# Attention scores on one Trainium2 core: from the whole TensorE array to its two halves of 64 rows, with maxima over two banks and weight loads on SyncE

## The chip, the core and the metric

The kernel runs on one core of one Trainium2 chip. The metric is the device time in microseconds, the median of three runs. TensorE (PE) multiplies, VectorE (DVE), ScalarE (ACT) and GpSimd (POOL) do the rest, and SyncE (SP) only issues transfers.

## The reference

A transformer block over x of 4 x 512 tokens, width 256: layer norm, then differential attention, plus a mixture of experts on the same normed rows (8 experts of three layers, the best two per token).

```
q1, k1, q2, k2, v = split(xn @ Wqkv)      # 16 heads; q and k of 8 per head, v of 16
A1 = softmax(causal(q1 k1^T / sqrt(8))) v
A2 = softmax(causal(q2 k2^T / sqrt(8))) v
diff = A1 - lam * A2;  diff = (1 - LAMBDA_INIT) * diff / rms(diff)
out = x + (diff over the heads) @ Wproj + experts(xn)
```

## The kernel before

All is in one function, with the order of each engine written by hand and semaphores between them. First x is normed and turned, and q, k and v are computed for each of the four batches. q and k are split into three bf16 parts each, and the parts are stacked (48 rows of products for a head) in two scratch tensors in memory.

Attention follows in 32 units. A unit is four heads of a batch with one of the two softmaxes; two units one behind the other (r even, then r odd in `unit_loop`) are the two softmaxes of the same heads. Each engine runs `unit_loop`, a loop over four units whose last round is written out. For a unit:

- `load` (L429) on SyncE brings the stacks: heads 0 and 1 on rows 0 to 47 of `q_ring` and `k_ring`, heads 2 and 3 on rows 48 to 95, zeros elsewhere, so that one matmul of the whole array gives one head.
- `scores` (L1158), A in the order below: queries by keys, 11 groups (`A_GROUPS`) of up to 512 columns of a bank, each head followed by a matmul that adds the causal mask. VectorE takes the maxima of each group (`maxima`, L906) and splits them into three bf16 parts (`max_part`, four small steps).
- `turn_max` (L1238), m: four transposes of the parts; ScalarE copies them to `mT` (`copy_mT`, L759), and SyncE puts them by DMA under the queries as rows 125 to 127 (`put_max`, L443), against rows of -1 in `k_ring`.
- `scores_T` (L1203), B: keys by queries, the maxima taken off by those rows, again 11 groups. ScalarE takes the exponential (L805) into `pt`, and GpSimd zeroes what lies behind the diagonal (L626), one mask for each of four key blocks.
- `values` (L1217), V: one for each key block, four heads in four column quarters of the array, f32. ScalarE copies the sum to `outT` (`copy_outT`, L764).
- `turn_rows` (L1229), o: the output is turned; VectorE divides by the row sums (`normalize`, L1042). For r even GpSimd then forms the difference of the two softmaxes and its squares (`difference`, L595). GpSimd also scatters routing slots (`scatter_slots`, L585), ahead of mask r % 2, and copies v for the next heads at r odd (L635).

What sets the order on TensorE is a string. In the step of a unit, B and V belong to that unit, except the last three B, which are the next unit's, m belongs to the next unit, A to the one after it, and o to the unit before:

```
ORDER = "AABABABmBABoBBAAVABVAABABVBV"
B_AHEAD = 3
A_BANKS, B_BANKS = (bank[0], bank[1], bank[7]), (bank[2], bank[3], bank[5])
V_BANKS = (bank[4], bank[6])
```

ScalarE issues the loads of expert weights in `load_weights` (L772), one in three units of four. After the units come the norms of the differences (the square root at L812, ScalarE's last `copy_outT` at L813), the output projection, and the experts in 39 tiles (L1332, L1355).

## Time and profile before

| | us |
|---|---|
| median of three runs | 743.61 (743.26 to 744.35) |
| profiled execution, span from first to last instruction | 742.2 |
| what lies around the span, against the median | 1.4 |
| TensorE, VectorE, ScalarE, GpSimd busy | 679.7, 408.6, 348.3, 347.0 |
| before attention, the units, norms and projection, experts | 95, 298, 27, 322 |

The profile is of one execution of its own, whose span is taken as its time. Engines appear as PE, PEld (weight loads), DVE, ACT, POOL and SP. A row of a timeline gives start, duration, engine, line, instruction, out<-in and the shapes; x8 means eight instructions of the kind in a row, from the start of the first to the end of the last. Matmuls overlap: their duration holds the way through the array, and the distance of two starts is what one costs. "Idle before" names what the engine waited for.

### The profile page before, as it was taken

What the parts mean: (1) busy time and instruction counts of PE and PEld (TensorE: products, weight loads), DVE (VectorE), ACT (ScalarE), POOL (GpSimd) and SP (SyncE); (2) the same over time, 40 slices, a digit from 0 to 9 for tenths busy, and PEclk for the clock granted to TensorE, in tenths of its full rate; (3) what the DMA queues carried; (4) which work ended last, traced back from release to release, by engine and by line L of the source; (5) the groups of instructions that cost most, each with busy time, mean ns of one, the idle gap of its engine ahead of it and who ended that gap; (6) DMA issues with size and microseconds to landing.
All of it is one profiled execution on the core that took longest, in us unless ns stands there. A gap on an engine that the chain in (4) does not pass through costs nothing.

```text
span 742.2 us, 18185 instructions
## 1 busy us (share of the span) xinstructions
PE 679.7 (92%) x5378; PEld 490.8 (66%) x5411; DVE 408.6 (55%) x874; ACT 348.3 (47%) x830; POOL 347.0 (47%) x554
## 2 busy tenths in 40 slices
PE   0999579999999999999986899999999999999991
PEld 0555345555555555555533799999999999999990
DVE  5676888888888888888847522332223322233210
ACT  0332257766666666666673142333333433334330
POOL 9343045555555555555566324344443444444421
PEclk9999889999999999999998999999999999999997
DMA  5469622313132313232117611212212122121124
GB/s 174 159 220 314 197 80 61 100 58 100 58 100 58 100 58 96 63 88 70 56 41 255 231 28 30 35 28 42 35 29 35 28 42 35 28 35 28 35 24 127
DMA packets 55997, 62.79 MB, mean 85 GB/s; under 512 B 7191, under 2 KB 48247, under 8 KB 55942
## 3 DMA queue, kind: packets, MB, share of 16 engines
q1 hardware_dynamic: 40662, 41.33, 17.5%
q0 software_dynamic: 8704, 10.37, 8.7%
q10 hardware_dynamic: 6608, 10.81, 4.7%
q8 instruction: 11, 0.18, 0.1%
q14 instruction: 12, 0.10, 0.0%
HBM read 39.84 MB, written 24.33 MB: 86 GB/s over the span
## 4 chain that ended last, share of the span: by engine, by line
PE 84%; DVE 7%; DMA 3%; issue 2%; ACT 2%; SPq 1%; POOL 0%; DVEq 0%; ACTq 0%; POOLq 0%
PE bank L1332 28%; PE bank L1224 11%; PE bank L1167 11%; PE bank L1355 10%; PE bank L1211 9%; PE bank L1169 4%; PE bank L1181 3%; PE bank L1234 2%; PE bank L1311 2%; PE bank L1243 1%; DVE mx L911 1%; PE bank L1325 1%; PE bank L1353 1%; DMA sums<-d_all,idx 1%; DVE big L882 1%
## 5 line engine op out<-in xcount | busy, mean ns | idle before, releaser
L911 DVE TENSOR_REDUCE mx<-bank 128x1 f32<-128x384 f32 (+3 forms) x352 | 207.7, 636 | 42.8 <-PE bank L1169 41.3
L805 ACT ACTIVATE shared<-bank 128x512 f32<-128x512 f32 (+1 forms) x352 | 180.2, 553 | 86.0 <-PE bank L1211 48.5
L840 ACT ACTIVATE d_all<-bank,b12T 128x128 f32<-128x128 f32 x312 | 89.1, 369 | 151.0 <-PE bank L1332 151.0
L1332 PE MATMUL bank<-d_all,x_all 128*128 128x128 f32 x1248 | 145.7, 275 | 0.1
L1332 PEld LDWEIGHTS bank<-d_all,x_all 128*128 128x128 f32 x1248 | 142.4, 192 | 0.4 <-ACT d_all L840 0.4
L1167 PE MATMUL bank<-shared,big 125*128 125x384 bf16 (+3 forms) x512 | 129.1, 303 | 9.9 <-DVE mx L911 8.1
L626 POOL TENSOR_SCALAR_AFFINE_SELECT shared<-shared 128x512 f32<-128x512 f32 x128 | 80.8, 639 | 93.7 <-ACT shared L805 92.7
L1111 DVE COPY d_all<-bank 128x256 f32<-128x256 f32 x39 | 16.6, 425 | 174.5 <-PE bank L1325 174.5
L1211 PE MATMUL bank<-big,shared 128*128 128x256 bf16 (+3 forms) x480 | 110.3, 297 | 1.4 <-ACT shared L805 0.9
L1169 PE MATMUL bank<-causal,identb 128*128 128x128 bf16 x512 | 98.7, 221 | 0.0
L1167 PEld LDWEIGHTS bank<-shared,big 125*128 125x128 bf16 x512 | 49.4, 98 | 70.3 <-DVE mx L911 60.5
L1224 PE MATMUL bank<-shared,vbuf 128*32 128x512 f32 (+3 forms) x1024 | 95.1, 444 | 0.8 <-POOL shared L626 0.8
L673 POOL DMA_INDIRECT sums<-d_all,idx x39 | 64.4, 1652 | 45.5 <-ACT d_all L847 24.0
L1355 PE MATMUL bank<-shared,d_all 128*128 x312 | 77.8, 392 | 0.0
L1211 PEld LDWEIGHTS bank<-big,shared 128*128 128x128 bf16 x512 | 45.7, 98 | 40.5 <-ACT shared L805 16.5
L662 POOL DMA_INDIRECT xg<-xn_rows,idx x39 | 50.9, 1304 | 32.6 <-POOL idx L659 31.4
L1117 DVE COPY x_all<-big 128x2048 f32 x39 | 47.6, 1224 | 30.3 <-PE bank L1332 30.0
L1355 PEld LDWEIGHTS bank<-shared,d_all 128*128 128x128 f32 x312 | 56.1, 189 | 10.7
L1169 PEld LDWEIGHTS bank<-causal,identb 128*128 128x128 bf16 x512 | 50.6, 99 | 9.8 <-issue 1.4
L591 POOL DMA_INDIRECT slot_rows<-pair_now,at_now x32 | 31.9, 998 | 25.5 <-POOL pair_now L588 23.8
L1332 PE MATMUL bank<-d_all,outT 128*128 128x128 f32 x320 | 40.2, 280 | 1.5 <-DVE outT L1117 1.5
L1332 PEld LDWEIGHTS bank<-d_all,outT 128*128 128x128 f32 x320 | 38.4, 196 | 1.7 <-DVE d_all L1111 1.7
(161 smaller groups left out, 683.7 us busy)
## 6 DMA issues: line engine op xcount, KB each, us to landing
big<-in_L_ffn_W ACTq DMA_DIRECT2D x16, 512.0 KB, 3.7
big<-q_stack SPq DMA_DIRECT2D x64, 96.0 KB, 2.2
shared<-k_stack SPq DMA_DIRECT2D x64, 96.0 KB, 2.2
shared<-in_L_ffn_W SPq DMA_DIRECT2D x8, 512.0 KB, 8.1
q_stack<-big SPq DMA_DIRECT2D x8, 384.0 KB, 3.1
k_stack<-big SPq DMA_DIRECT2D x8, 384.0 KB, 3.3
x_all<-in_L_attn_x SPq DMA_DIRECT2D x4, 512.0 KB, 9.1
q_stack<-big SPq DMA_DIRECT2D x8, 256.0 KB, 3.2
```

The lines of the kernel that those rows point to most:

```text
L626: pool.affine_select(out=diag, in_=diag, compare_op=ALU.is_ge, fill=0.0, base=0, pattern=[[0, 4], [1, P]], channel_multiplier=-1).then_inc ...
L662: pool.indirect_dma_start(out=xg[:, q, :], out_offset=None, in_=xn_rows, in_offset=bass.IndirectOffsetOnAxis(ap=idx[:, q, :], axis=0)).the ...
L673: pool.indirect_dma_start(out=sums, out_offset=bass.IndirectOffsetOnAxis(ap=idx[:, 2, :], axis=0), in_=ybuf[:, q, :], in_offset=None, comp ...
L805: act.activation(pt[kb][:, h0:h0 + heads, :], src, ACT.Exp, scale=SCALE).then_inc(exp_done, 2 if last and n == M_AT - 1 else 1)
L840: ins = act.activation(hT[layer][:, q, c, :], bank[2 * layer + q][:, c * P:(c + 1) * P], ACT.Gelu, bias=b12T[:, bass.ds((layer * NE + e) * ...
L911: dve.tensor_reduce(mx[:, r % 2, h0:h0 + heads, t], src, X, ALU.max).then_inc(s_read, 2 if first and n == O_AT - 1 else 1)
L1167: pe.matmul(o, q_ring[0:MAX_AT, r, h0 + c, t * P:(t + 1) * P], k_ring[0:MAX_AT, r, (h0 + c) % 2, 0:w], start=True, stop=False)
L1169: mm = pe.matmul(o[:, t * P:(t + 1) * P], identb[:, :], causal[:, :], start=False, stop=True)
L1211: mm = pe.matmul(B_BANKS[n % 3][:, c * w:(c + 1) * w], k_ring[:, r, (h0 + c) % 2, kb * P:(kb + 1) * P], q_ring[:, r, h0 + c, kb * P:T], st ...
L1224: mm = pe.matmul(V_BANKS[r % 2][32 * hh:32 * hh + 32, kb * P:T], v_unit[:, r // 2, kb, hh, :], pt[kb][:, hh, :], start=(kb == 0), stop=(kb ...
L1332: mm = pe.matmul(o[:, c * P:(c + 1) * P], w[:, k * H + c * P:k * H + (c + 1) * P], rows[:, k, :], start=(k == 0), stop=(k == chunks - 1))
L1355: mm = pe.matmul(y, hT[1][:, q, k, :], w3_sb[:, bass.ds((e * HC + k) * D, D)], start=False, stop=(k == HC - 1))
```

## The change

The stacks of heads 0 and 1 stay on rows 0 to 47, those of heads 2 and 3 move to rows 64 to 111. A matmul of 48 rows now takes one half of the array's rows, and heads c and c + 2 are issued one behind the other, one on each half, into the two banks of a pair.

- A has 6 groups of 2 x 1 or 2 x 2 heads for 11. The causal mask is two matmuls for each half and group (128 columns, then the 64 further ones, for all heads of the group at once) for one per head. There are two pairs of banks (`pair_of`) for three single banks. One VectorE instruction takes the maxima over both banks of a pair.
- The maxima have two bf16 parts for three, so two small steps for four; m is one transpose with 32 rows of output for four with 12. SyncE puts the parts under the queries of either half, two transfers for one.
- B has 6 groups for 11, each over two of three banks in turn, with one exponential for each bank: 12 for 11.
- V has one bank for two; `copy_outT` follows in the same step, before the last exponentials, and o turns it in the next.
- `load_weights` goes from ScalarE to SyncE, behind `put_max` and `load`, which change places.
- The fills of the rings are gone; constants for the masks (`unit64`, `behind`) and a fill of `outT` are new. q and k use banks 4 and 5, v 6 and 7, before the units.

```diff
-        ORDER = "AABABABmBABoBBAAVABVAABABVBV"
-        OUT_AT = 3
+        ORDER = "ABmVABAVoBAVBAVBAB"
         B_AHEAD = 3
+        M_WITH = 3
+        OUT_AT = 1
...
-        A_BANKS, B_BANKS = (bank[0], bank[1], bank[7]), (bank[2], bank[3], bank[5])
-        V_BANKS = (bank[4], bank[6])
+        B_BANKS, V_BANK = bank[4:7], bank[7]
...
+        def pair_of(r, n):
+            return pairs_ps[(r + n + 1) % 2]
...
             def put_max(i, r):
 
-                sp.wait_ge(exp_done, NS * (4 * i + r) + M_AT + 1 + 3)
-                sp.dma_start(q_ring[MAX_AT:P, r, :, :], mT[:, r % 2, :]).then_inc(max_rows[r], 16)
+                sp.wait_ge(mT_ready, 4 * i + r + 1)
+                for s in range(2):
+                    sp.dma_start(q_ring[64 * s + MAX_AT:64 * s + ROWS, r, :, :],
+                                 mT[4 * KB * s:4 * KB * (s + 1), r % 2, :]).then_inc(max_rows[r], 16)
...
             def step(i, r, tail):
+                if not (tail and r == 3):
+                    put_max(i + (r + 1) // 4, (r + 1) % 4)
                 if not (tail and r > 0):
                     load(i + (r + 3) // 4, (r + 3) % 4)
-                if not (tail and r == 3):
-                    put_max(i + (r + 1) // 4, (r + 1) % 4)
+                load_weights(i, r)
...
             def copy_outT(i, r):
 
-                act.wait_ge(pv_done, KB * (4 * i + r) + KB)
-                act.activation(outT[:, (r + 1) % 2, :], V_BANKS[(r + 1) % 2][:, :], ACT.Copy).then_inc(outT_ready, 1)
...
+                act.wait_ge(pv_done, KB * (4 * i + r + 1) + KB)
+                act.activation(outT[:, r % 2, :], V_BANK[:, :], ACT.Copy).then_inc(outT_ready, 1)
+
+            def exponents(i, r, g):
+                kb, c0, heads, w = B_GROUPS[g]
+                act.wait_ge(st_ps, NG * (4 * i + r) + g + 1)
...
+                for h in range(2):
+                    src = B_BANKS[(2 * g + h) % 3][:, 0:w * heads].rearrange("p (c n) -> p c n", c=heads)
+                    act.activation(pt[kb][:, 2 * h + c0:2 * h + c0 + heads, :], src, ACT.Exp, scale=SCALE
+                                   ).then_inc(exp_done, 1)
...
             act.activation(rms[:, 0:B - 1, :], ssq_b[:, 0:B - 1], ACT.Sqrt).then_inc(rms_ready, 1)
-            copy_outT(UNITS // 4, 0)
...
-                src = A_BANKS[n % 3][:, 0:w * heads].rearrange("p (h n) -> p h n", h=heads)
-                dve.tensor_reduce(mx[:, r % 2, h0:h0 + heads, t], src, X, ALU.max
+                src = pair_of(r, n)[:, :, 0:w * heads].rearrange("p s (c n) -> p s c n", c=heads)
+                dve.tensor_reduce(mx[:, r % 2, :, c0:c0 + heads, t], src, X, ALU.max
                                   ).then_inc(s_read, 2 if first and n == O_AT - 1 else 1)
...
                 for c in range(heads):
-                    o = A_BANKS[n % 3][:, c * w:(c + 1) * w]
-                    pe.matmul(o, q_ring[0:MAX_AT, r, h0 + c, t * P:(t + 1) * P],
-                              k_ring[0:MAX_AT, r, (h0 + c) % 2, 0:w], start=True, stop=False)
-                    mm = pe.matmul(o[:, t * P:(t + 1) * P], identb[:, :], causal[:, :], start=False, stop=True)
+                    for s in range(2):
+                        pe.matmul(pair[:, s, c * w:(c + 1) * w], q_ring[own[s], r, c0 + c, t * P:(t + 1) * P],
+                                  k_ring[own[s], r, c0 + c, 0:w], start=(c == 0), stop=False,
+                                  skip_group_check=True)
+                for k, width in enumerate((P, 64)):
+                    for s in range(2):
+                        o = pair[:, s, 0:heads * w].rearrange("p (c n) -> p c n", c=heads)
+                        mm = pe.matmul(o[:, :, t * P + 64 * k:(t + 1) * P], unit64[halves[s], k, :],
+                                       behind[halves[s], 0:width].unsqueeze(1).to_broadcast([64, heads, width]),
+                                       start=False, stop=True, skip_group_check=True)
...
-                pe.wait_ge(exp_done, NS * (4 * i + r + 1) + n + 1)
+                pe.wait_ge(exp_done, 2 * (NG * (4 * i + r) + g + 1))
                 for c in range(heads):
-                    mm = pe.matmul(B_BANKS[n % 3][:, c * w:(c + 1) * w],
-                                   k_ring[:, r, (h0 + c) % 2, kb * P:(kb + 1) * P],
-                                   q_ring[:, r, h0 + c, kb * P:T], start=True, stop=True)
...
+                    for s in range(2):
+                        rows = slice(64 * s, 64 * s + ROWS)
+                        mm = pe.matmul(B_BANKS[(2 * g + s) % 3][:, c * w:(c + 1) * w],
+                                       k_ring[rows, r, c0 + c, kb * P:(kb + 1) * P],
+                                       q_ring[rows, r, c0 + c, kb * P:T], start=True, stop=True)
+                mm.then_inc(st_ps, 1)
```

How the order moves, first on TensorE. Before, around the turn of the maxima in a step (L1167 and L1169 are A, L1211 is B, L1243 is m, L1234 is o):

```order
L1211 MATMUL bank<-big,shared 128x384
L1241 REGISTER_ALU
L1243 MATMUL bank<-identb,mparts 12x128 x4
L1209 REGISTER_ALU
L1211 MATMUL bank<-big,shared 128x384
L1164 REGISTER_ALU
L1167 MATMUL bank<-shared,big 128x384
L1169 MATMUL bank<-causal,identb 128x128
L1209 REGISTER_ALU
L1211 MATMUL bank<-big,shared 128x384
L1232 REGISTER_ALU
L1234 MATMUL bank<-ident,outT 128x128 x4
```

Now, from the start of a step (L1179 and L1185 are A, L1230 is B, L1259 is m, L1242 is V):

```order
L1173 ISA
L1179 MATMUL pair<-big 128x128 x4
L1185 MATMUL pair<-behind,unit 128x256 x2
L1185 MATMUL pair<-behind,unit 128x2x64 x2
L1226 ISA
L1230 MATMUL bank<-big 128x384 x2
L1259 MATMUL bank<-identb,mparts 32x128
L1240 ISA
L1242 MATMUL bank<-shared,vbuf 32x512 x4
L1173 REGISTER_ALU
L1179 MATMUL pair<-big 128x256 x4
```

The maxima are turned right behind A0 and the fourth B of a unit, and its first V stands at once behind them, ahead of the next A.

On SyncE, one step before (L439 and L441 are `load`, L446 `put_max`):

```order
L432 ISA
L439 ISA
L439 DMA big<-q_stack 48x2x512
L441 DMA shared<-k_stack 48x2x512
L439 ISA
L439 DMA big<-q_stack 48x2x512
L441 DMA shared<-k_stack 48x2x512
L445 ISA
L446 DMA big<-mT 3x4x512
```

And now (L460 is `put_max`, L453 and L454 `load`, L476 `load_weights`):

```order
L458 REGISTER_ALU
L460 DMA big<-mT 2x8x128 x2
L446 ISA
L453 ISA
L453 DMA big<-q_stack 48x2x512
L454 DMA big<-k_stack 48x2x512
L453 ISA
L453 DMA big<-q_stack 48x2x512
L454 DMA big<-k_stack 48x2x512
L476 ISA
L476 DMA big<-in_L_ffn_W 128x2x512
```

The maxima go first, in two transfers; the loads and the expert weights follow them.

## Rows read from the trace of the kernel before

**Rows 1.** The page: the span, and busy us (share of the span).
```profile
span 742.2 us, 18185 instructions
...
PE 679.7 (92%) x5378; PEld 490.8 (66%) x5411; DVE 408.6 (55%) x874; ACT 348.3 (47%) x830; POOL 347.0 (47%) x554
```
**Rows 2.** Windows, one unit: stretch, length, busy us per engine, clock, DMA share, GB/s.
```profile
213.87:223.29 9.42, 9.37 (x92) 4.97 (x96) 7.92 (x19) 6.62 (x15) 5.71 (x13) 1.00 0.32 99
```
**Rows 3.** Timeline of TensorE in that unit: start us, us, engine, line.
```profile
213.81 1.06 PE L1224 MATMUL bank<-shared,vbuf 128*32 128x512 f32 x8
214.80 0.39 PE L1167 MATMUL bank<-shared,big 125*128 125x512 bf16 x1
...
218.12 0.39 PE L1211 MATMUL bank<-big,shared 128*128 128x512 bf16 x1
218.44 0.43 PE L1224 MATMUL bank<-shared,vbuf 128*32 128x128 f32 x8
...
221.75 0.66 PE L1234 MATMUL bank<-ident,outT 128*128 128x128 f32 x4
222.24 0.60 PE L1211 MATMUL bank<-big,shared 128*128 128x256 bf16 x4
```
**Rows 4.** Timeline of VectorE in that unit: the maxima and the first small step.
```profile
213.81 1.01 DVE L911 TENSOR_REDUCE mx<-bank 128x1 f32<-128x384 f32 x2
...
216.67 1.89 DVE L911 TENSOR_REDUCE mx<-bank 128x1 f32<-128x512 f32 x3 [0.69 <-PE bank L1169]
218.59 0.40 DVE L920 CAST mparts<-mx 128x16 bf16<-128x16 f32 x1
...
219.47 0.69 DVE L911 TENSOR_REDUCE mx<-bank 128x4 f32<-128x512 f32 x1
```
**Rows 5.** Timeline of ScalarE: exponentials of 512 columns, in three places.
```profile
213.32 1.09 ACT L805 ACTIVATE shared<-bank 128x512 f32<-128x512 f32 x2
...
218.55 0.60 ACT L805 ACTIVATE shared<-bank 128x512 f32<-128x512 f32 x1 [0.21 <-PE bank L1211]
...
243.75 0.60 ACT L805 ACTIVATE shared<-bank 128x512 f32<-128x512 f32 x1 [1.10 <-PE bank L1211]
```
**Rows 6.** Timeline of GpSimd: last mask and scatter (245), masks of the last units (384).
```profile
244.51 0.64 POOL L626 TENSOR_SCALAR_AFFINE_SELECT shared<-shared 128x512 f32<-128x512 f32 x1 [0.96 <-ACT shared L805]
...
246.56 0.99 POOL L591 DMA_INDIRECT slot_rows<-pair_now,at_now  x1 [0.79 <-POOL pair_now L588]
...
384.47 0.64 POOL L626 TENSOR_SCALAR_AFFINE_SELECT shared<-shared 128x512 f32<-128x512 f32 x1 [0.42 <-ACT shared L805]
...
388.19 0.64 POOL L626 TENSOR_SCALAR_AFFINE_SELECT shared<-shared 128x512 f32<-128x512 f32 x1
...
390.95 1.82 POOL L626 TENSOR_SCALAR_AFFINE_SELECT shared<-shared 128x512 f32<-128x512 f32 x3
```
**Rows 7.** SyncE's issue of the maxima; a small transfer, KB each, us to landing.
```profile
221.96 0.78 SPq L446 DMA_DIRECT2D big<-mT  x1
...
shared<-big POOLq DMA_DIRECT2D x4, 6.0 KB, 1.8
```
**Rows 8.** Timeline of TensorE in the last two units: the first V of each.
```profile
382.28 1.06 PE L1224 MATMUL bank<-shared,vbuf 128*32 128x512 f32 x8
...
389.46 1.06 PE L1224 MATMUL bank<-shared,vbuf 128*32 128x512 f32 x8
...
391.65 1.59 PE L1224 MATMUL bank<-shared,vbuf 128*32 128x384 f32 x24 [0.80 <-POOL shared L626]
```
**Rows 9.** Timeline of ScalarE behind its last exponential.
```profile
391.50 1.28 ACT L812 ACT_TABLE_LOAD   x1
392.80 0.36 ACT L812 ACTIVATE rms<-ssq 128x192 f32<-128x192 f32 x1
```
**Rows 10.** The first unit: a window as in rows 2, and the first V.
```profile
97.00:99.00 2.00, 2.00 (x11) 0.98 (x10) 1.59 (x4) 1.77 (x4) 1.72 (x2) 0.50 0.71 257
...
100.81 0.64 PE L1224 MATMUL bank<-shared,vbuf 128*32 128x512 f32 x4
```

More of the change, by code:

```diff
@@ L97, in sem @@
             return ctx.enter_context(nc.semaphore(name))
-        bank = [ctx.enter_context(nc.psum_tensor(f"bank{k}", [P, 512], F32)) for k in range(8)]
+        pairs_ps = [ctx.enter_context(nc.psum_tensor(f"pair{k}", [P, 2, 512], F32)) for k in range(2)]
+        bank = [pairs_ps[k // 2][:, k % 2, :] for k in range(4)]
+        bank += [ctx.enter_context(nc.psum_tensor(f"bank{k}", [P, 512], F32))[:, :] for k in range(4, 8)]
         W12 = NE * (KC + HC) * H
@@ L327, in groups_of @@
             for t in range(KB):
-                heads = min(4, 512 // width(t))
-                gs += [(t, h, heads, width(t)) for h in range(0, 4, heads)]
+                heads = min(2, 512 // width(t))
+                gs += [(t, c, heads, width(t)) for c in range(0, 2, heads)]
             return gs
@@ L429, in load @@
             def load(i, r):
-                if not (isinstance(i, int) and 4 * i + r < 3):
-                    sp.wait_ge(exp_done, NS * (4 * i + r - 2) + 3)
+                if not (isinstance(i, int) and 4 * i + r < 4):
+                    sp.wait_ge(exp_done, 2 * NG * (4 * i + r - 3) + 3)
                 def heads(stack, s):
@@ L523, in _ @@
                                             base=0, pattern=[[-1, P]], channel_multiplier=1))
-            own.done(pool.affine_select(out=causal[:, :], in_=causal[:, :], compare_op=ALU.is_ge, fill=NEG,
+            own.done(pool.affine_select(out=unit64[:, :, :], in_=unit64[:, :, :], compare_op=ALU.not_equal,
+                                        fill=1.0, base=0, pattern=[[64, 2], [-1, P]], channel_multiplier=1))
+            own.done(pool.affine_select(out=behind[:, :], in_=behind[:, :], compare_op=ALU.is_ge, fill=NEG,
                                         base=0, pattern=[[-1, P]], channel_multiplier=1))
@@ L791, in step @@
             def step(i, r, tail):
                 last = tail and r == 3
-                for g, (kb, h0, heads, w) in enumerate(B_GROUPS):
-                    n = b_place(g)
-                    if n == M_AT + 1 and not last:
+                for n in range(NG):
+                    g = B_AHEAD + n
+                    if g == M_WITH and not last:
                         copy_mT(i + (r + 1) // 4, (r + 1) % 4)
-                    if g == OUT_AT:
-                        load_weights(i, r)
+                    if n == NG - OUT_AT:
@@ L799, in step @@
                         copy_outT(i, r)
-                    act.wait_ge(st_ps, NS * (4 * i + r + 1) + n + 1)
-                    if g == 0 or B_GROUPS[g - 1][0] != kb:
-                        act.wait_ge(pv_done, KB * (4 * i + r) + kb + 1)
-                    src = B_BANKS[n % 3][:, 0:w * heads].rearrange("p (h n) -> p h n", h=heads)
-                    act.activation(pt[kb][:, h0:h0 + heads, :], src, ACT.Exp, scale=SCALE
-                                   ).then_inc(exp_done, 2 if last and n == M_AT - 1 else 1)
+                    if g < NG:
+                        exponents(i, r, g)
+                    elif not last:
+                        exponents(i + (r + 1) // 4, (r + 1) % 4, g - NG)
@@ L808, in _ @@
+            for g in range(B_AHEAD):
+                exponents(0, 0, g)
             act.sem_inc(outT_ready, 1)
@@ L956, in _ @@
                 if b == B - 1:
-                    for k in range(4):
-                        max_part(0, 0, k)
+                    max_parts(0, 0)
                 for k in range(KB):
@@ L1004, in _ @@
             dve.wait_ge(rank_ps, 2)
[L1005 removed]
+            do(dve.tensor_copy(cnt, bank[7][:, TT * NE:(TT + 1) * NE]))
             do(dve.tensor_tensor(full, cnt.unsqueeze(2).to_broadcast([P, NE, TT]),
@@ L1257, in ranks @@
                 for t in range(TT):
-                    mm = pe.matmul(bank[6][:, 0:NE], onesb[:, :], oh12[:, t, :], start=(t == 0), stop=(t == TT - 1))
+                    mm = pe.matmul(bank[7][:, TT * NE:(TT + 1) * NE], onesb[:, :], oh12[:, t, :], start=(t == 0),
+                                   stop=(t == TT - 1), skip_group_check=True)
                 mm.then_inc(rank_ps, 1)
             pe.wait_ge(lg_ready, TT)
-            turn_max(0, 0, alone=True)
+            turn_max(0, 0)
             ranks()
```

212 lines of the change are left out of this document (99 added, 113 removed).

## The prediction

> **What bounds the kernel now.** I read the page's busy shares first, then the windows of one unit, then the timelines engine by engine. TensorE is busy 92% of the span, VectorE 55%, ScalarE 47%, GpSimd 47% [rows 1]. Attention is 32 units (16 head groups, two softmaxes each) of 9.42 us, and in one of them TensorE is busy 9.37 us, VectorE 7.92, ScalarE 6.62, GpSimd 5.71, at a granted clock of 1.00, 2.4 GHz [rows 2]. So 30 units with all their work (282 us) are bound by TensorE alone; 320 us of experts behind them are left as they are. The question is what limits a unit once TensorE has less to do.
>
> **TensorE's own work.** I name instructions by what they make: A0 to A5 the six score groups of the unit after next (read by VectorE for the maxima), B0 to B5 the transposed scores (read by ScalarE), V0 to V3 the values, o the turn of the output, m the turn of the maxima. Four 256-column matmuls take 0.60 us where one takes 0.27, so each adds 0.11 us [rows 3], or 0.056 us per 128 columns; a 512-column one is followed after 0.22 us. Before, A takes 16 such matmuls (2.17 us) and B as many (2.17); the masks 16 of 128 columns (0.90); m four of 128 (0.22). After, A and B are 8 pairs each. If the halves of a pair run side by side, A and B fall to 1.09 us each; the masks become 12 pairs of 1,536 columns in all (0.68), m is one (0.06). V stays: V0 starts 0.99 us before what follows [rows 3], V3, with 0.43 us of duration where V0 has 1.06, 0.36; V1 and V2 lie between (0.78, 0.57), 2.70 in all. o is 0.49 us. That makes 6.11 us. From the 512-column B at 218.12 to V3 at 218.44 there are 0.32 us instead of 0.22 [rows 3]: 0.10 us for entering the other split of the array; seven such changes make 0.7. TensorE needs 6.8 us of 9.4.
>
> No row has two matmuls on two row halves, so their overlap is bounded by 1 and 2. The nearest row is V: eight matmuls on four column quarters. V0 has 384 columns more in each than V3, 3,072 in all, and takes 0.63 us more: 4.9 columns per ns, where the 256-column matmuls give 256 in 0.11, 2.3 per ns. The split array did two at once there. I take two at once, and keep one at once for the range. The Trainium skill, TensorE: Matmul & The Clock Gate, Measured speedup vs the span model, has four row tiles at 3.07 times one; by that share two halves would be some 1.5 times one, an estimate from the page, and the sum below would lose about 9 us, for 746. No row here shows it; it is the mild end of rival (1).
>
> **The other engines.** VectorE reads the same 5,120 elements, in 6 instructions for 11. Two of 384 last 1.01 us, three of 512 1.89, one of 512 0.69 [rows 4]: 0.60 each, of which 0.53 are elements, so 0.07 goes with each instruction saved, 0.35 us. Of four small steps on the maxima two go (the first takes 0.40 us [rows 4], I give 0.2 to 0.4 to each): 7.1 us are left. Reading two banks at once could cost from nothing to a second 0.07 us each; I take nothing, VectorE has 1.9 us of room. ScalarE: 12 exponentials for 11, same elements; two of 512 last 1.09, so 0.49 each [rows 5], 0.39 and 0.28 for 384 and 256 by columns; the copy of the maxima has 128 columns for 512, some 0.2 us by the same scale. GpSimd does exactly what it did.
>
> The Trainium skill, TensorEngine Tiling (Array Packing), PSUM Bottleneck, says that tiling speeds up TensorE and not the emptying of PSUM. That rule makes an emptying engine the bound. Worked out from the rows, VectorE's 7.1 us would then be the unit, 2.3 less, 69 us in all for 30; I keep it as the far end of rival (3). The rows give less, because the order is a chain.
>
> **The chain of a pair of units.** Hand-overs: matmul to ScalarE, 0.17 us of pipeline and 0.04 (218.12 + 0.39 to 218.55); ScalarE to GpSimd 0.16 (243.75 + 0.60 to 244.51) [rows 3, 5, 6]; mask 0.64 long, then 0.06 to TensorE (390.95 + 0.64 to V at 391.65 [rows 6, 8]). GpSimd in the first unit of a pair (r even) follows its last mask with the difference: 384.47 to 388.19, 3.72 us from the start of mask 3 to that of mask 0. In the second (r odd) it puts the slot scatter between mask 0 and mask 1: 388.19 to 390.95, 2.76 us [rows 6]. Behind it come a copy and the next scatter: from mask 3 at 244.51 to 246.56 + 0.99, 3.04 us.
>
> Now walk the new order, A0 B3 m V0 A1 B4 A2 V1 o B5 A3 V2 B0 A4 V3 B1 A5 B2, from m of a first unit at 0. V0 0.06 to 1.05, A1 to 1.44, B4 to 1.66, A2 to 1.91. Maxima copied at 0.42, exponentials of B3 to 1.29, mask 1 1.45 to 2.09: V1 waits for it, 2.15 to 2.93. o to 3.42, B5 3.52 to 3.63, its exponentials 3.84 to 4.49, mask 3 4.65 to 5.29, V3 5.35 to 5.71. Then GpSimd: mask 0 of the second unit 8.37 to 9.01, though TensorE is at that V0 by 8.40 (B1 to 5.93, exponentials to 7.12, output copy to 7.61, first exponential of B2 to 8.09, B3, m). V0 at 9.07, mask 1 11.13 to 11.77 behind the scatter, V1 11.83 to 12.61, o, B5 to 13.31, exponentials to 14.17, mask 3 14.33 to 14.97, V3 to 15.39, B1 15.61, exponentials to 16.80, output copy 17.29, first exponential of B2 17.77, B3, m at 18.08. GpSimd's mask 0 is ready at 18.01. A pair is 18.08 us for 18.83 before: TensorE's 2.6 us become waits of V0 and V1 on masks. 15 pairs give **-11.2**.
>
> Last two units. Before, V0 to V0 is 7.18 us (382.28 to 389.46) and from there to the end of V3 3.78 (391.65 + 1.59) [rows 8], without A work. The walk has masks and difference on that path too: 9.01 and 6.39. **+4.4**.
>
> End. ScalarE's table load for the root started at 391.50 [rows 9]; the last output copy, L813, stands behind it. Now the load stands behind the copy, which waits for V3: copy 0.6, load 1.28, root 0.36, so 2.2 after V3, where the root was ready at 392.80 + 0.36, as V3 ended. **+2.3**.
>
> Start. VectorE has ten fewer maxima instructions of 0.07, two fewer small steps and no fill of a bank (512 columns, as much as one maxima instruction): 1.8 us. V0 of unit 0 started at 100.81, and TensorE came to it busy, at a clock of 0.50 (1.2 GHz) after its idle time [rows 10]. Now only three instructions stand ahead of it, and GpSimd's scatter and first mask (2.3 + 0.64): some 4 us earlier, of which V0 and V1 at the lower clock give about 2 back. **-2**.
>
> Moved DMAs. SyncE now issues two transfers for the maxima, then four loads, then the weights. The one before took 0.78 us of queue, a small transfer lands in 1.8 [rows 7]. Two issues from 0.45 and 1.8 to 2.2 us of landing are over by 3.4, at worst (counted from the end of the issue) by 4.2; B0 asks at 4.7. Cost nothing; without that cover it would hold B0, A4 and V3. ScalarE is free of 0.4 us of issue in three units of four, off the path.
>
> **Sum**: -2 - 11.2 + 4.4 + 2.3 = -6.5. The profiled execution has a span of 742.2 [rows 1], 1.4 under the median of 743.6; with as much around it the forecast is 737.
>
> **Rivals.** (1) *The halves don't run side by side.* Then A and B cost what they did. In a pair V1 comes 0.7 later (A1, B4, A2 at twice the time), B5 twice 0.1, V3 of the second unit 0.6, B1 and B3 0.4: 2.0 us. 20.1 for 18.83, 15 times, and +5 for ends: 768, slower. It decides from a loss of a fifth of the overlap on; Against it: V's two at once. 0.20 together. (2) *Hand-overs cost more than I took.* A pair has some 16 of them on its path; 0.05 us more each is 0.8 per pair, +12: 749. For it: units before never waited, so waits on TensorE are hardly seen. 0.03 each would eat the gain. 0.18. (3) *GpSimd doesn't hold TensorE.* Then each unit is the 8.40 us of the m-to-m chain: 30 x 1.02 off, ends +3.4: 717. Its far end, VectorE alone the bound, is 675. Against it: 388.19 to 391.65 shows V waiting behind the scatter [rows 6, 8]. 0.18, of which 0.02 for the far end. My forecast has 0.44.
>
> The range leaves 1 in 10 beyond the whole loss of overlap above 757 and as much below 716. A measurement of this kernel tells some 0.2% from no change. Faster by more: forecast and (3), less the forecast's edge: 0.60; slower: most of (1) and (2): 0.32; between: 0.08.
>
> **What would show it.** V0 to V0 near 9.05 us in every unit; V0 of the second unit of a pair waiting 0.6 us for GpSimd and V1 0.6 again; TensorE near 75% busy; the two matmuls of a pair starting together. Wrong if paired matmuls start 0.22 us apart at 512 columns, if B0 waits for a DMA, or if VectorE has no idle time.

## The result, and the profile after

The changed kernel takes 771.02 us (769.32 to 772.36) where the kernel before took 743.43 in the same comparison: a ratio of 1.037 (95% interval 1.035 to 1.039). It is **slower**; the forecast was 737, faster, with a range that ended at 757. The profiled execution has a span of 770.1 us, 27.9 more than before [rows 1].

The page of the changed kernel: its first rows, and the row of section 2 that gives TensorE's granted clock in 40 equal slices, in tenths.

```profile
span 770.1 us, 17834 instructions
...
PE 657.6 (85%) x5570; PEld 447.3 (58%) x5571; DVE 384.2 (50%) x649; ACT 337.0 (44%) x861; POOL 338.9 (44%) x555
...
PEclk9999588799888989888988799999999999999996
```

TensorE is busy for 22 us less than before and the kernel is 28 us longer. No other engine is near being full. What is new is the clock row: through the attention stage it reads 7, 8 or 9 from slice to slice, where the windows below have 1.00 for the kernel before.

Windows of the changed kernel: stretch, length, busy us of PE, PEld, DVE, ACT and POOL with their counts, granted clock, DMA share, GB/s. The first is the 30 units from V0 of the first to V0 of the 31st; the next two lie in one unit.

```profile
94.37:403.70 309.33, 261.31 (x2782) 110.81 (x2783) 216.85 (x299) 184.44 (x417) 157.39 (x315) 0.85 0.24 71
...
209.00:212.00 3.00, 2.80 (x18) 0.88 (x20) 0.00 (x0) 0.66 (x2) 2.04 (x5) 0.50 0.11 31
212.50:219.00 6.50, 5.50 (x72) 2.39 (x68) 6.24 (x10) 5.12 (x11) 3.50 (x7) 1.00 0.10 31
```

And the kernel before over the same 30 units:

```profile
100.81:382.28 281.47, 279.08 (x2589) 147.08 (x2617) 231.13 (x505) 195.62 (x391) 156.05 (x314) 1.00 0.26 76
```

A unit took 9.38 us before, at a clock of 1.00, and takes 10.31 now, at 0.85. Inside one unit the clock stands at 0.50 (1.2 GHz) from 209 to 212 us and at 1.00 (2.4 GHz) from 212.5 to 219. The timeline of TensorE around that place (start us, us, engine, line, what; in brackets the idle time before it and its releaser) shows where:

```profile
206.75 0.34 PE L1230 MATMUL bank<-big 50*128 50x384 bf16 x2 [0.39 <-ACT shared L812]
206.93 0.28 PE L1179 MATMUL pair<-big 48*128 48x128 bf16 x4
207.04 0.33 PE L1185 MATMUL pair<-behind,unit 64*128 64x256 bf16 x4
208.12 0.34 PE L1230 MATMUL bank<-big 50*128 50x384 bf16 x2 [0.74 <-ACT shared L812]
208.38 0.23 PE L1259 MATMUL bank<-identb,mparts 128*32 128x128 bf16 x1
209.20 1.94 PE L1242 MATMUL bank<-shared,vbuf 128*32 128x512 f32 x8 [0.58 <-POOL shared L663]
211.06 0.61 PE L1179 MATMUL pair<-big 48*128 48x256 bf16 x4
211.47 0.53 PE L1185 MATMUL pair<-behind,unit 64*128 64x256 bf16 x4
211.79 0.63 PE L1230 MATMUL bank<-big 50*128 50x256 bf16 x4
212.21 0.40 PE L1179 MATMUL pair<-big 48*128 48x384 bf16 x2
...
215.11 0.39 PE L1230 MATMUL bank<-big 50*128 50x512 bf16 x2
215.34 0.38 PE L1179 MATMUL pair<-big 48*128 48x512 bf16 x2
...
219.42 1.93 PE L1242 MATMUL bank<-shared,vbuf 128*32 128x512 f32 x8
```

Three waits stand in a row, 0.39 us ahead of B2 and 0.74 ahead of B3, both for ScalarE, and 0.58 ahead of V0 for GpSimd. Then V0 takes 1.94 us where it took 1.06 [rows 3], and A1 and B4 0.61 and 0.63 where 0.39 and 0.38 are their durations at the full clock. By V0's duration one can count: it is over 1.2 us in 24 of the 32 units, and 1.06 or 1.07 in the other eight. (The first of the 24 starts before the clock has risen at all, so that 23 of them are falls inside the stage.) From each of these eight the next V0 follows after 9.2 to 9.5 us; from a slow one, up to the 31st unit, after 10.0 to 11.7. The rows at 215 also answer rival (1): B0's two matmuls of 512 columns, one on each half, are followed by A4's after 0.23 us, the time of one. The halves do run side by side.

GpSimd in the same place, from the difference to mask 1 of the second unit:

```profile
205.21 0.75 POOL L637 TENSOR_TENSOR d_all<-a 128x256 f32 x1
...
208.51 0.63 POOL L663 TENSOR_SCALAR_AFFINE_SELECT shared<-shared 128x512 f32<-128x512 f32 x1
209.09 0.19 POOL L624 COPY at_now<-slot_at 128x1 int32 x1
209.21 0.18 POOL L625 COPY pair_now<-pairs 128x2 f32 x1
210.19 1.00 POOL L628 DMA_INDIRECT slot_rows<-pair_now,at_now  x1 [0.80 <-ACT shared L812]
211.21 0.65 POOL L663 TENSOR_SCALAR_AFFINE_SELECT shared<-shared 128x512 f32<-128x512 f32 x1
```

Mask 0 ends at 209.14 and V0 starts at 209.20; mask 1 comes 2.7 us behind mask 0, with the scatter between. That is as walked.

The last units and the end: V0 and V3 of TensorE in the last unit, then ScalarE's table load behind the output copy.

```profile
413.50 1.75 PE L1242 MATMUL bank<-shared,vbuf 128*32 128x512 f32 x8 [0.67 <-POOL shared L663]
...
419.82 0.42 PE L1242 MATMUL bank<-shared,vbuf 128*32 128x128 f32 x8 [0.98 <-POOL shared L663]
```
```profile
420.31 0.60 ACT L802 ACTIVATE outT<-bank 128x512 f32<-128x512 f32 x1 [1.34 <-PE bank L1242]
420.93 1.28 ACT L834 ACT_TABLE_LOAD   x1
```

So the 27.9 us divide as follows. To V0 of the first unit: 94.37 for 100.81, -6.4. Thirty units: 309.3 for 281.5, +27.9. From V0 of the 31st unit to the end of the last V3: 16.5 (403.70 to 420.24) for 11.0 (382.28 to 393.24), +5.6. Behind it: 349.9 for 349.0, +0.9.

### The profile page after: what moved, and what is told of

Its sections match the earlier page's. It is cut to its first block, busy times and chain, and to the rows that moved or that the text cites. A ratio compares the mean times of both kernels' runs of the same rounds, so it can differ in the third digit from the quotient of the medians.

```text
span 770.1 us, 17834 instructions
## 1 busy us (share of the span) xinstructions
PE 657.6 (85%) x5570; PEld 447.3 (58%) x5571; DVE 384.2 (50%) x649; ACT 337.0 (44%) x861; POOL 338.9 (44%) x555
## 4 chain that ended last, share of the span: by engine, by line
PE 66%; DVE 11%; POOL 7%; issue 6%; ACT 3%; DMA 3%; SPq 2%; ACTq 1%; POOLq 1%; DVEq 0%
PE pair L1348 27%; PE bank L1242 12%; PE bank L1371 9%; DVE mx L932 5%; PE pair L1179 3%; PE bank L1230 3%; POOL shared L663 3%; PE pair L1252 3%; PE bank L1199 2%; ACT shared L812 2%; PE pair L1185 2%; PE pair L1327 2%; POOL squares L645 1%; DVE mparts L939 1%; PE bank L1341 1%
## 5 line engine op out<-in xcount | busy, mean ns | idle before, releaser
L932 DVE TENSOR_REDUCE mx<-pair 128x4 f32<-128x512 f32 (+2 forms) x192 | 195.9, 1045 | 80.4 <-PE pair L1185 79.4
L812 ACT ACTIVATE shared<-bank 128x512 f32<-128x512 f32 (+2 forms) x384 | 180.6, 524 | 124.1 <-PE bank L1230 123.8
L861 ACT ACTIVATE d_all<-pair,b12T 128x128 f32<-128x128 f32 x312 | 89.2, 369 | 150.8 <-PE pair L1348 150.8
L1348 PE MATMUL pair<-d_all,x_all 128*128 128x128 f32 x1248 | 145.7, 275 | 0.6 <-ACT d_all L861 0.6
L1348 PEld LDWEIGHTS pair<-d_all,x_all 128*128 128x128 f32 x1248 | 142.4, 192 | 0.9 <-ACT d_all L861 0.8
L1242 PE MATMUL bank<-shared,vbuf 128*32 128x512 f32 (+3 forms) x1024 | 119.6, 544 | 16.4 <-POOL shared L663 14.4
L1230 PE MATMUL bank<-big 50*128 50x256 bf16 (+3 forms) x512 | 74.4, 332 | 35.2 <-ACT shared L812 34.4
L1179 PE MATMUL pair<-big 48*128 48x384 bf16 (+3 forms) x512 | 75.0, 335 | 5.2 <-DVE mx L932 3.5
L1230 PEld LDWEIGHTS bank<-big 50*128 50x128 bf16 x512 | 23.0, 102 | 78.7 <-ACT shared L812 68.3
L1185 PE MATMUL pair<-behind,unit 64*128 64x128 bf16 (+2 forms) x768 | 59.1, 235 | 0.0
L1179 PEld LDWEIGHTS pair<-big 48*128 48x128 bf16 x512 | 22.5, 101 | 58.1 <-issue 42.9
L1185 PEld LDWEIGHTS pair<-behind,unit 64*128 64x128 bf16 x768 | 40.7, 106 | 23.1 <-issue 2.4
L628 POOL DMA_INDIRECT slot_rows<-pair_now,at_now x32 | 32.0, 1001 | 25.6 <-POOL pair_now L625 13.6
L1348 PE MATMUL pair<-d_all,outT 128*128 128x128 f32 x320 | 39.1, 275 | 1.5 <-DVE outT L1125 1.5
L1242 PEld LDWEIGHTS bank<-shared,vbuf 128*32 128x32 f32 x1024 | 21.4, 114 | 32.2 <-POOL shared L663 23.2
```

Source lines behind the costliest of these rows:

```text
L812: act.activation(pt[kb][:, 2 * h + c0:2 * h + c0 + heads, :], src, ACT.Exp, scale=SCALE).then_inc(exp_done, 1)
L861: ins = act.activation(hT[layer][:, q, c, :], bank[2 * layer + q][:, c * P:(c + 1) * P], ACT.Gelu, bias=b12T[:, bass.ds((layer * NE + e) * ...
L932: dve.tensor_reduce(mx[:, r % 2, :, c0:c0 + heads, t], src, X, ALU.max).then_inc(s_read, 2 if first and n == O_AT - 1 else 1)
L1179: pe.matmul(pair[:, s, c * w:(c + 1) * w], q_ring[own[s], r, c0 + c, t * P:(t + 1) * P], k_ring[own[s], r, c0 + c, 0:w], start=(c == 0), s ...
L1185: mm = pe.matmul(o[:, :, t * P + 64 * k:(t + 1) * P], unit64[halves[s], k, :], behind[halves[s], 0:width].unsqueeze(1).to_broadcast([64, h ...
L1230: mm = pe.matmul(B_BANKS[(2 * g + s) % 3][:, c * w:(c + 1) * w], k_ring[rows, r, c0 + c, kb * P:(kb + 1) * P], q_ring[rows, r, c0 + c, kb ...
```

## The experiments

**Theory C (clock).** TensorE's many short waits make its granted clock fall to 1.2 GHz; the loss is mostly the work then done at half speed. **Theory P (order).** GpSimd's order and the hand-overs hold the unit, and the low clock only fills time that would be waited. What tells them apart: fill TensorE's waits with work that computes nothing that is kept, and leave every dependence as it is; or take the waits away by order alone.

**1. Filled waits.** The edit for "warm" (three of the added matmuls ahead of B3, two ahead of V0); "warm_b3_only" has two and "warm_one" one, ahead of B3 alone; "wait_no_matmul" keeps the two waits and has no matmul.

```diff
+            def keep_busy(n):
+                pe.wait_ge(slots_ready, 1)
+                for _ in range(n):
+                    pe.matmul(V_BANK[:, :].rearrange("p (c n) -> p c n", c=4), identb[:, :],
+                              behind[:, :].unsqueeze(1).to_broadcast([P, 4, P]), start=True, stop=True,
+                              skip_group_check=True)
             def scores_T(i, r, g):
                 kb, c0, heads, w = B_GROUPS[g]
+                if g == M_WITH:
+                    pe.wait_ge(outT_ready, 4 * i + r + 1)
+                    keep_busy(3)
...
                     pe.wait_ge(v_ready, 2 * i + r // 2 + 1)
+                    keep_busy(2)
```

> The changed kernel with five matmuls a unit added that compute nothing that is kept (a 128x128 one on a 128x512 pattern, written into the value bank, which V0 then overwrites): three ahead of B3, where TensorE waits 0.3 to 0.7 us for ScalarE, and two ahead of V0, where it waits 0.6 us for GpSimd in every other unit. Theory C (the clock): TensorE's granted clock falls to 0.50 (1.2 GHz) after these waits and V0, A1 and B4 run at half speed in most units; in the units of the changed kernel whose V0 ran at 1.00 (1.06 us) the unit took 9.2 to 9.5 us, over all 10.3. With the waits filled the clock stays at 1.00, V0 takes 1.06 us in nearly all units, a unit 9.3 to 9.5 us, and the time is 771 - 32 x 0.9 = 742 us (735 to 750). Theory P (the order of GpSimd's work and the hand-overs alone hold the unit, and the low clock only fills time that is waited anyway): the unit stays at 10.3 us or grows by what the added matmuls take outside the waits, up to 5 x 0.22 us: 771 to 790 us.

> The changed kernel with only two of the five added matmuls of the run 'warm', both ahead of B3, behind the wait for the outT copy. In 'warm' the clock was 1.00 in every unit between the first and the last, V0 took 1.06 us, and a unit 9.69 us; there the five matmuls took 1.4 us, of which the waits hid about 1.1. Theory C: if the wait ahead of B3 (the longest, 0.3 to 0.7 us) is what brings the clock down, two matmuls of 0.22 us (0.27 by the row) inside it hold the clock at 1.00 and cost nothing: the unit takes 9.3 to 9.5 us, 771 - 32 x 0.9 = 742 us (738 to 750). If the waits for GpSimd ahead of V0 and for ScalarE ahead of B2, which stay open, are enough to bring it down, V0 is at half speed in part of the units: 750 to 762 us. Theory P (order alone): 771.

> The changed kernel with one added matmul ahead of B3 where 'warm_b3_only' had two (745.4 us, V0 at 1.06 us in every unit from the second to the next to last). Half of the dose: if any filled part of the wait ahead of B3 is enough, the clock stays at 1.00 and the time is 745 us again (742 to 748), since the waits then take their 9.2 to 9.4 us a unit; if the clock depends on how much of TensorE's time stands empty, it falls in some units, 1.0 us each: 748 to 765 us, between the two kernels. Theory P (order alone) expected 771 for this one and for the last and has nothing left for it.

> The control for 'warm', 'warm_b3_only' and 'warm_one': the changed kernel with the two waits that these put ahead of B3 (for the outT copy, and for the slots, which is long past) and no matmul. Theory C: nothing is gained, TensorE stands as long as before, V0 is at half speed in most units: 771 us, and at most 0.1 us a unit more for the waits: 768 to 775 us. If it was the waits' effect on the order of the hand-overs that made the unit shorter, and not the matmuls, this comes out at 745 to 757 us too.

Measured: see the table below. One unit of "warm_b3_only" in TensorE's timeline, L1224 being the added matmuls, and its window over the 30 units:

```profile
216.25 0.34 PE L1240 MATMUL bank<-big 50*128 50x384 bf16 x2 [0.39 <-ACT shared L812]
...
217.23 0.61 PE L1224 MATMUL bank<-behind,identb 128*128 128x512 bf16 x2 [0.36 <-ACT outT L802]
217.77 0.34 PE L1240 MATMUL bank<-big 50*128 50x384 bf16 x2
218.04 0.23 PE L1269 MATMUL bank<-identb,mparts 128*32 128x128 bf16 x1
218.72 1.06 PE L1252 MATMUL bank<-shared,vbuf 128*32 128x512 f32 x8 [0.45 <-POOL shared L663]
...
221.43 0.85 PE L1252 MATMUL bank<-shared,vbuf 128*32 128x384 f32 x8 [0.69 <-POOL shared L663]
```
```profile
94.78:377.31 282.53, 241.24 (x2842) 104.70 (x2843) 216.99 (x299) 184.41 (x417) 157.49 (x315) 0.99 0.27 78
```

The same unit of the control:

```profile
227.25 0.34 PE L1233 MATMUL bank<-big 50*128 50x384 bf16 x2 [0.74 <-ACT shared L812]
227.51 0.23 PE L1262 MATMUL bank<-identb,mparts 128*32 128x128 bf16 x1
228.35 1.74 PE L1245 MATMUL bank<-shared,vbuf 128*32 128x512 f32 x8 [0.60 <-POOL shared L663]
```
```profile
96.15:402.07 305.92, 258.07 (x2783) 110.22 (x2783) 216.78 (x299) 184.41 (x417) 157.43 (x315) 0.86 0.25 72
```

Work added to TensorE makes the kernel 25.6 us *shorter* (745.4 for 771.0), and the same waits without the work give 771.1. In the units the added matmuls cost nothing: the 7th, 9th and 15th unit, which kept the clock in both kernels, take 9.21, 9.38 and 9.19 us in the one and in the other. The waits for GpSimd ahead of V0 and V1 are still there, and the unit falls from 10.31 to 9.42 us with them. Theory P falls for this part. One matmul a unit leaves 3 of 32 V0 slow, those of the first and the last unit, as with two, and one between; it costs 2.2 us more than two, of which the one fall is 0.7 (a unit of 10.15 us for 9.42) and an attention stage that starts later (96.22 for 94.78) most of the rest. Its 747.6 lies at the edge between what I expected if any filled part of the wait is enough (742 to 748) and if not (748 to 765). The two matmuls came out at 745.4, inside 738 to 750; five hold the clock as well as two but cost 11 us more: in "warm" the unit is 9.77 us at the full clock, since V0 stands behind two of them when its mask is ready. There my expectation of 742 (735 to 750) had priced them at nothing, and 756.5 misses it.

**2. GpSimd's work in another order**, alone and with the five matmuls.

```diff
             def difference(i, r):
+                difference_sum(i, r)
+                difference_rest(i, r)
+
+            def difference_sum(i, r):
...
                 pr.then_wait(pool.tensor_tensor(squares[:, :, :], d, d, ALU.mult))
+
+            def difference_rest(i, r):
...
                 for kb in range(KB):
-                    if kb == r % 2:
+                    if kb == 2:
                         scatter_slots(i, r)
+                    if kb == 1 and r % 2 == 1:
+                        difference_rest(i, r - 1)
...
                 if r % 2 == 0:
-                    difference(i, r)
+                    difference_sum(i, r)
```

> The changed kernel with GpSimd's work in another order and nothing added: after mask 3 of an even unit only the sum and the squares of the difference (which the next odd unit's DVE step needs), the three halvings and the last sum between mask 0 and mask 1 of the odd unit, and the scatter of every unit between its mask 1 and mask 2 instead of ahead of mask 0 or 1. Mask 0 of an odd unit is then done by about 1.3 us earlier and mask 1 by about 0.9 us earlier. Theory P (GpSimd's order holds the unit): V0 of the odd unit and V1 wait no more for GpSimd, the even unit goes from 9.2 to about 8.4 to 8.7 us at the full clock, and if the clock comes back with the shorter waits the time is near 771 - 45 = 726 us. Theory C (the clock is the loss, and the waits for ScalarE ahead of B2 and B3 are enough to bring it down): the waits for GpSimd go, the half-speed V0, A1 and B4 stay in most units, and the unit falls by 0.3 to 0.6 us only: 750 to 762 us.

> Both edits: GpSimd's work in the new order, and the five matmuls a unit ahead of B3 and V0. If the clock and GpSimd's order are two causes that add, the clock stays at 1.00 and the unit falls to 8.6 to 8.9 us: 771 - 32 x 1.55 = 721 us (715 to 732), below the kernel before. If only one of them counts, it comes out no lower than the better of the two alone.

"poolspread" gains 21 us, a little more than theory C expected. A unit of it in TensorE's timeline and ScalarE's:

```profile
185.90 0.64 PE L1250 MATMUL bank<-shared,vbuf 128*32 128x256 f32 x8 [0.50 <-POOL shared L671]
...
188.72 0.34 PE L1238 MATMUL bank<-big 50*128 50x384 bf16 x2 [0.39 <-ACT shared L820]
...
190.08 0.34 PE L1238 MATMUL bank<-big 50*128 50x384 bf16 x2 [0.71 <-ACT shared L820]
...
190.47 1.07 PE L1250 MATMUL bank<-shared,vbuf 128*32 128x512 f32 x8
```
```profile
186.98 2.17 ACT L820 ACTIVATE shared<-bank 128x512 f32<-128x512 f32 x4 [1.30 <-PE bank L1238]
189.03 0.60 ACT L810 ACTIVATE outT<-bank 128x512 f32<-128x512 f32 x1
189.51 0.89 ACT L820 ACTIVATE shared<-bank 128x384 f32<-128x384 f32 x2
```

The waits ahead of V0 and V1 are gone, and the unit at the full clock is as long as in the changed kernel, 9.2 to 9.5 us: V2 now waits 0.50 for the mask behind the scatter, and ScalarE, idle for 1.30 us until B0, then has 3.4 us of work in a row (186.98 to 190.40), for whose parts B2 and B3 wait. What the edit gained came through the clock: 12 slow V0 in place of 24, counted in the slowest of its runs (752.3 us). "warm_spread" then could not add up: both edits touch the same loss, and it is 4 us *slower* than "poolspread", its unit 9.71 us by the five matmuls. My 721 is missed by 33 us; the 8.4 to 8.7 us of a unit free of GpSimd needed ScalarE's pile-up to go as well.

**3. B0 and B1 earlier**, so that ScalarE's work is spread; then with GpSimd's, whose scatter is now cut in two (the small copies behind mask 0, the DMA behind mask 1); then with the output copy behind B2's exponentials.

```diff
-        ORDER = "ABmVABAVoBAVBAVBAB"
+        ORDER = "ABmVABAVoBABVABVAB"
```

> One edit to the changed kernel: in TensorE's order of a unit, the next unit's B0 stands ahead of V2 and B1 ahead of V3 (ABmVABAVoBABVABVAB for ABmVABAVoBAVBAVBAB). In the trace ScalarE waits 1.3 us for B0 and then has 3.6 us of work in a row (four exponentials of 0.54 us, the outT copy of 0.60, the first of B2), and TensorE waits for it ahead of B2 and B3. With B0 and B1 each about 1.0 us earlier, the waits ahead of B2 and B3 shrink by up to 0.9 us together. Theory C and the unevenness of ScalarE: the waits get short and fewer units lose the clock: unit 9.3 to 9.7 us, 740 to 755 us. If GpSimd holds V0 and V1 anyway (mask 0 behind the difference in odd units), the gain is half of that at most: 755 to 768.

> The run 'b_earlier' with GpSimd's work spread as in 'poolspread', but the scatter's two small copies behind mask 0 and its DMA behind mask 1, which hides its 0.8 us wait between the two; in 'poolspread' mask 2 came 0.5 us late behind the whole scatter. No matmul is added. Then no engine but ScalarE's 6.5 us and TensorE's own 7 to 8 us is in the way: at the full clock 8.6 to 8.9 us a unit, 771 - 32 x 1.5 = 722 us; if the clock still falls in half of the units, +0.5 us each: 738 us. Range 716 to 742; above 745 it would say that a wait which I don't see holds the unit.

> As 'spread2_b_earlier', and the outT copy of ScalarE stands behind the exponentials of B2, not ahead of them: B3 waits for the first of them only, 0.6 us earlier; V0, which needs the copy, comes 0.4 us or more behind B3. If B3's wait for ScalarE was still on the path, 0.2 to 0.5 us a unit less than 'spread2_b_earlier' (6 to 16 us); if V0 now waits for the copy, the same or up to 0.2 us a unit more.

"b_earlier" alone is at 756.6: above the 740 to 755 for a clock that holds in more units, and inside the 755 to 768 that I had given for the case that GpSimd still holds the unit. Its trace shows that wait: V0 of every second unit stands 0.48 to 0.59 us for GpSimd. Both orders together give 735.4, **below the kernel before** (ratio 0.992, 0.988 to 0.996): 8.7 to 9.0 us a unit at the full clock (8.6 to 8.9 expected), and 10.1 to 10.8 behind each of the six slow V0. Its ten runs fall into two groups, six from 732.5 to 736.0 and four from 742.1 to 742.7, with a lower mean clock in the second (0.946 to 0.949 for 0.957 to 0.961); the trace is of a run of the first group, and the second is hardly below the kernel before. The late output copy gained nothing. Its runs fall into the same two groups, five from 733.1 to 735.4 and five from 742.5 to 744.0, so the medians (738.9 for 735.4) differ by how many fell into each; its trace, with 11 slow V0, is of the second. At the full clock its units are as long as without it, 8.7 to 9.0 us, and the trace shows why:

```profile
195.97 0.23 PE L1270 MATMUL bank<-identb,mparts 128*32 128x128 bf16 x1 [0.86 <-DVE mparts L952]
```

B3 no longer waits for ScalarE, and m waits longer for the last small steps of VectorE, 0.62 to 0.90 us for 0.26 to 0.53.

**4. Both orders and one or two added matmuls.**

> 'spread2_b_earlier' (735.4 us) with one added matmul ahead of B3, inside its 0.3 to 0.5 us wait for ScalarE. There the units at the full clock took 8.7 to 9.0 us, and five at half speed 10.1 to 10.5. Theory C: the clock stays at 1.00, 32 units at 8.86 us, 735.4 - 5 x 1.3 = 729 us (726 to 732), with runs closer together than the 732.5 to 742.7 there. Without an effect on the clock: 735 to 740.

> The same with two added matmuls ahead of B3. Inside the wait there is room for one; the second costs up to 0.2 us in the units with the shorter wait: at the full clock 729 + 32 x 0.1 = 732 us (728 to 737). If one is not enough to hold the clock and two are, this one is the faster of the two.

TensorE's timeline with one, L1236 being the added matmul, and the window over 30 units:

```profile
208.64 0.39 PE L1236 MATMUL bank<-behind,identb 128*128 128x512 bf16 x1
209.03 0.34 PE L1252 MATMUL bank<-big 50*128 50x384 bf16 x2
209.88 0.23 PE L1281 MATMUL bank<-identb,mparts 128*32 128x128 bf16 x1 [0.51 <-DVE mparts L953]
210.07 1.07 PE L1264 MATMUL bank<-shared,vbuf 128*32 128x512 f32 x8
```
```profile
93.48:360.03 266.55, 242.94 (x2814) 99.99 (x2814) 210.53 (x300) 185.44 (x420) 157.25 (x315) 0.99 0.30 83
```

726.0 and 725.5 us, 0.978 of the kernel before (0.976 to 0.979): the fastest here, and with runs within 1.5 us. Both are below what I expected, 729 us (726 to 732) and 732 us (728 to 737): the second matmul costs nothing, and one already holds the clock from the second unit to the 31st. The wait left in the unit is m's for VectorE's small steps, 0.26 to 0.53 us.

**5. The weight loads moved alone**, in the kernel before (ScalarE keeps a wait for the router's last step, so that its first output copy stays where it was).

```diff
                 if not (tail and r == 3):
                     put_max(i + (r + 1) // 4, (r + 1) % 4)
+                load_weights(i, r)
...
                     if g == OUT_AT:
-                        load_weights(i, r)
+                        if r == 0:
+                            act.wait_ge(rt, RT_STEPS)
                         copy_outT(i, r)
```

> The kernel before with one part of the change alone: the experts' weight loads (three of every four units) issued by SyncE behind its load and its row of maxima, not by ScalarE. My walk costs this at nothing, since SyncE waits most of the time, and at most 24 issues x 0.05 us gained on ScalarE: 743 us (742 to 744). If the weights hold up the queue of the maxima's rows (the rival for this part), B0 waits for them after three units of four, by up to 24 x 0.35 us: 751 us.

743.2 us, ratio 1.000 (0.999 to 1.001): this part costs and gains nothing, as expected. (`put_max` and `load` keep their old order here; no run has their exchange alone.)

All runs: median of the kernel, its ratio to the kernel before with the interval, the mean unit (V0 of the first to V0 of the 31st, over 30), and in how many of 32 units V0 took over 1.2 us. The last two columns are of the one profiled execution. Each ratio is to the kernel before as it ran beside that kernel, 743.4 to 743.7 us, and 742.4 beside "warm_one" and the two with both orders and added matmuls.

| kernel | us | ratio | unit us | slow V0 |
|---|---|---|---|---|
| before (beside the change) | 743.4 | | 9.38 | 0 |
| the change | 771.0 | 1.037 (1.035 to 1.039) | 10.31 | 24 |
| wait_no_matmul | 771.1 | 1.037 (1.035 to 1.039) | 10.20 | 20 |
| warm_one | 747.6 | 1.007 (1.005 to 1.009) | 9.46 | 3 |
| warm_b3_only | 745.4 | 1.003 (1.001 to 1.004) | 9.42 | 2 |
| warm | 756.5 | 1.018 (1.015 to 1.020) | 9.77 | 2 |
| poolspread | 749.8 | 1.008 (1.006 to 1.010) | 9.61 | 12 |
| warm_spread | 753.9 | 1.014 (1.012 to 1.016) | 9.71 | 2 |
| b_earlier | 756.6 | 1.018 (1.013 to 1.023) | 9.68 | 8 |
| spread2_b_earlier | 735.4 | 0.992 (0.988 to 0.996) | 9.15 | 6 |
| spread2_b_earlier_out_late | 738.9 | 0.992 (0.988 to 0.996) | 9.36 | 11 |
| spread2_b_earlier_warm_one | 726.0 | 0.978 (0.976 to 0.979) | 8.89 | 2 |
| spread2_b_earlier_warm_two | 725.5 | 0.977 (0.976 to 0.979) | 8.89 | 2 |
| weights_on_sync | 743.2 | 1.000 (0.999 to 1.001) | | |

## Why the prediction was wrong, step by step

**The step that failed is the walk of a pair.** It turned most of the 2.6 us of TensorE's work that a unit saves into waits, and priced every instruction around them by rows taken at a clock of 1.00 [rows 2, 3]. TensorE before had next to no waits in these units (279.1 us busy of 281.5), and the clock stood at 1.00. With the waits it fell in 23 units, and a unit takes 10.31 us where the walk has 9.04; with the clock held by two matmuls it takes 9.42. The prediction even had the other level in hand: it charged the start with a clock of 0.50 "after its idle time" [rows 10], and did not ask the same of the waits that it made itself. Of the three rivals none named it either. By spans, holding the clock gives 770.1 - 743.7 = **26.4 us**, of the 34.4 by which the forecast (735.7 by span) missed. The other 8.0 are +12.2 in 30 units, +1.4 in the last ones, -4.0 at the start and -1.6 behind the last V3.

**The walk's sizes at the full clock** were near. "warm_b3_only" has pairs of 18.6 to 18.8 us for 18.08 predicted: 12.2 us over 30 units (282.5 for 281.5 - 11.2 = 270.3). Of these, 0.9 are the walk's 18.83 for a pair before, which was 18.76 over the 30 units, and some 2.3 are the first unit, which took 11.67 us: it starts with the clock not yet risen, and the walk had counted its slow V0 and V1 at the start. The other pairs are 0.5 to 0.7 us longer than walked. In one of them (m at 209.14 to m at 227.95) 0.3 us are GpSimd's difference (mask 3 to mask 0 is 214.03 to 218.03, 4.00 us, for 3.72 [rows 6]), 0.12 lie between m and V0 of the first unit, which follows after 0.18 or 0.19 (227.95 to 228.13) for 0.06 in the walk, 0.1 more up to mask 3, and 0.3 between V1 of the second unit and the next m. So without a fall of the clock the forecast would still have failed: 745.4, no faster than before, and less the 2.3 us of the first unit about the same as before. That is rival (2), which had 749 for 0.8 us more a pair; the clock lies on top of it.

**Waits where they were predicted.** In the changed kernel's slow units V0 of the second unit of a pair waits mostly 0.6 to 0.7 us for GpSimd, with the clock held 0.26 or 0.45 ("warm_b3_only") and 0.42 or 0.61 ("warm_one"), and V1 0.69 where the clock is held, against 0.6 and 0.6 predicted. Mask 1 comes 2.0 us behind V0's start, for 2.1. Behind a slow V0 of the 2nd to 30th unit no V1 waits: there some 0.7 us of the half-speed work fill time that would be waited, and so much theory P had right. The waits of B2 and B3 for ScalarE were in the walk too, but not named as what would matter. TensorE was to be near 75% busy and was 84% in the 30 units (261.3 of 309.3 us), and 85% with the clock held and two matmuls added (241.2 of 282.5). That sign was badly chosen: the walk's 6.8 us a unit are distances of starts, and a busy time also holds the way through the array.

**Two at once**: right, though the nearest row was misread. V's rows are f32 and were set against the rate of bf16 rows. In the same trace f32 matmuls of 128 columns on the whole array cost 0.117 us each (1,248 at L1332, 145.7 us busy), 1.1 columns per ns; by that rate V's 4.9 are four quarters at once. The row stands for the overlap all the more, but of column quarters, and that row halves do the same was a guess that came true. **VectorE**: 216.9 us busy over 30 units, 7.2 a unit for 7.1; two banks in one instruction cost nothing that shows (1,024 elements of a pair in 1.23 us and 512 in 0.69, a difference of 0.54, the price of 512 elements). **Moved DMAs and weights**: nothing, right; B0 never waited for a DMA. **Start**: -6.4 to V0 of the first unit, for some -4; the 2 us that the walk gives back for V0 and V1 at the lower clock lie behind that point, in the first unit. The kernels here that share its start have that V0 between 93.3 and 96.4, so some 3 us of this differ from one execution to another. **Last two units** +5.6 for +4.4, part of it again V0 at 1.94 and 1.75 us. **End** +0.9 for +2.3: the table load stands behind the output copy as predicted (420.93), and the root is over at 422.58, 2.3 us behind V3 where the walk has 2.2. Only 0.9 of it reached the end; no run shows what else the path behind V3 waited for.

**Rival (3)**, GpSimd not in the way, was walked as 8.40 us a unit. No single edit reached it: "poolspread" kept the waits for ScalarE ahead of B2 and B3, "b_earlier" those for GpSimd ahead of V0, both with 9.2 to 9.5 us a unit, and with both orders m waited for VectorE, at 8.7 to 9.0 us. The time it gave, 717, is 8.5 us under the fastest kernel here.

What stays open: why the clock fell in some units and not in others with nearly the same waits. In the changed kernel the V0 at 250.81 took 1.07 us with waits of 0.39, 0.74 and 0.41 us ahead of B2, B3 and itself, the one at 209.20 took 1.94 with 0.39, 0.74 and 0.58. No run here tells what decides. Nor does a run separate the empty time from the kind of work: the change also gives most matmuls half of the rows, and the added ones use all of them. For the empty time speak the orders that only move it, with 12, 8 and 6 slow V0 for 24. The Trainium skill, TensorE: Matmul & The Clock Gate, A second HAM failure mode: psum-queue depth-cycling, describes a kernel in which TensorE is idle briefly and often between groups of matmuls, and the clock swings between its two levels. The runs here agree: between V0 of the first unit and that of the 30th no wait of TensorE is over 0.74 us, and the clock goes back and forth between 0.50 and 1.00. Whether the PSUM banks have a part in it, as in that kernel, no run here shows.

## What to carry to other kernels

When a change makes the bound engine wait where it never waited, and that engine is TensorE, the work around the new waits can't be priced at the full clock: put the half-speed row beside each term and ask what the sum is then. To test it, fill a wait with a matmul whose result is overwritten; if the kernel gets shorter by added work, and not by the same wait without it, it was the clock. And freeing one engine pays only when the order of the others is redone for it: here the same two halves, with two orders spread and one matmul added, took the kernel from 771 to 726 us.

## What was not expected of the hardware

- One matmul of 512 columns a unit, in a wait of TensorE of 0.7 us, moved the granted clock over 30 units from 0.86 (the control) to 0.98 and saved 23 us (771.1 to 747.6 us), though one fall was left between the first unit and the last.
- After a fall the clock came back while TensorE worked on: 0.50 from 209.0 to 212.0 us and 1.00 from 212.5 on. Units that kept the clock took 9.2 to 9.5 us; of the others most took 10.0 to 10.8, and five 11.5 to 11.7.
- Where the clock falls in some units only, the runs of a kernel spread: 732.5 to 742.7 us, in two groups, for "spread2_b_earlier", 725.5 to 726.4 us with the one matmul that holds it.
